# Dense stage inside the edge loop, and the MLP of a pair of groups as three matmuls of 512 columns

**Profiler page.** The page is one execution under the profiler, slowest core; times in us unless marked ns, Lnnn a source line. Parts: engine busy times, 40 slices in busy tenths (PEclk is TensorE's granted clock), DMA queues, the critical chain, the costliest instruction groups (busy, mean ns, idle before and its releaser), DMA issues. The chain is left out here.

```text
span 2209.2 us, 69563 instructions
## 1 busy us (share of the span) xinstructions
PE 1729.1 (78%) x25025; PEld 1219.8 (55%) x25025; DVE 1514.7 (69%) x2769; ACT 688.1 (31%) x1659; POOL 1557.2 (70%) x1688
## 2 busy tenths in 40 slices
PE   5887877788777778787777877878777787777795
PEld 5655555555555555555555555555555555555583
DVE  4766766676667666666666666766667666676577
ACT  3322222232222222222222222222222222222378
POOL 4777777777777777777777777777777777777202
PEclk8899999999999999999999999999999999999895
DMA  9333333433333334333333433333343333333103
GB/s 351 113 112 112 111 112 111 141 112 112 111 113 112 112 110 141 111 112 111 112 110 112 141 113 111 111 112 111 113 140 112 110 112 111 112 110 110 41 1 117
DMA packets 118831, 256.41 MB, mean 116 GB/s; under 512 B 31394, under 2 KB 63740, under 8 KB 118172
## 3 DMA queue, kind: packets, MB, share of 16 engines
q0 software_dynamic: 78496, 211.81, 33.5%
q1 hardware_dynamic: 38732, 34.48, 4.7%
q10 hardware_dynamic: 1584, 9.86, 1.1%
HBM read 243.08 MB, written 12.95 MB: 116 GB/s over the span
## 5 line engine op out<-in xcount | busy, mean ns | idle before, releaser
L482 POOL DMA_INDIRECT xg<-up_table,idx x1612 | 1524.0, 945 | 514.8 <-issue 487.0
L647 PE MATMUL sum_ps<-prod,shot 128*32 128x128 f32 (+1 forms) x12896 | 547.8, 312 | 420.8 <-DVE prod L546 420.8
L647 PEld LDWEIGHTS sum_ps<-prod,shot 128*32 128x32 f32 x12896 | 431.1, 112 | 466.0 <-DVE prod L546 460.3
L540 DVE TENSOR_TENSOR prod<-radial_ps,xg 128x512 f32<-128x512 f32 x403 | 278.6, 691 | 504.4 <-DMA xg<-up_table,idx 494.4
L444 ACT ACTIVATE quarters<-sum_ps 128x256 f32<-128x256 f32 x403 | 154.9, 384 | 1139.1 <-PE sum_ps L647 1134.5
L628 PE MATMUL radial_ps<-m,r 64*128 64x256 f32 x3224 | 475.1, 415 | 0.0
L546 DVE TENSOR_TENSOR prod<-radial_ps,xg 128x768 f32<-128x768 f32 x403 | 382.1, 948 | 0.0
L543 DVE TENSOR_TENSOR prod<-radial_ps,xg 128x768 f32<-128x768 f32 x403 | 382.0, 948 | 0.0
L628 PEld LDWEIGHTS radial_ps<-m,r 64*128 64x128 f32 x3224 | 288.4, 193 | 138.8 <-issue 118.0
L524 DVE TENSOR_TENSOR shot<-shared_ps,sh_all 128x512 f32<-128x512 f32 x403 | 278.8, 692 | 69.4 <-DVE shared_ps L512 43.2
L436 ACT ACTIVATE hid<-mlp_ps 128x512 f32<-128x512 f32 x404 | 241.3, 597 | 250.7 <-PE mlp_ps L612 192.4
(11 more groups left out here) (108 smaller groups left out, 577.3 us busy)
## 6 DMA issues: line engine op xcount, KB each, us to landing
xg<-up_table,idx POOLq DMA_INDIRECT x1612
rbf_t<-in_rbf SPq DMA_DIRECT2D x200, 64.0 KB
xin<-in_x_pairs SPq DMA_DIRECT2D x10, 640.0 KB, 9.2
up_table<-up_out ACTq DMA_DIRECT2D x10, 640.0 KB, 7.7
x_all<-in_x_sets SPq DMA_DIRECT2D x4, 1600.0 KB, 7.2
out<-res SPq DMA_DIRECT2D x48, 128.0 KB, 1.7
sh_all<-in_sh ACTq DMA_DIRECT2D x1, 3232.0 KB, 11.6
dst_i<-in_dst SPq DMA_DIRECT2D x1, 808.0 KB, 6.4
```

Source lines behind the costliest of these rows:

```text
L482: nc.gpsimd.indirect_dma_start(out=xg[:, b, t, :], out_offset=None, in_=up_table[:, :], in_offset=bass.IndirectOffsetOnAxis(ap=idx[:, b, t ...
L540: nc.vector.tensor_tensor(o[:, :, 0:5:4, :], rad[:, :, 0:2 * C].rearrange("p t (s c) -> p t s c", c=C), rows[:, :, 0:C].unsqueeze(2).broad ...
L647: last = nc.tensor.matmul(o, shot[:, b, tile, harmonic, :], terms, start=(tile, harmonic, quarter) in STARTS, stop=(tile, harmonic, quarte ...
```

**Starting point.**

| | us |
|---|---|
| median of three runs | 2212.73 |
| the profiled execution, its own time | 2211.28 |
| span of the profile | 2209.2 |
| TensorE busy | 1729.1 |
| VectorE busy | 1514.7 |
| ScalarE busy | 688.1 |
| GpSimd busy | 1557.2 |
| first and last gather issued at | 48.3 and 2062.1 |
| last product of the edge loop begins at | 2067.80 |

**Task.**

```python
up0 = h0 @ W_up0; up1 = einsum('ncx,cd->ndx', h1, W_up1)        # a row of 256 per node
r = silu(silu(silu(edge_rbf @ M1) @ M2) @ M3)                   # 16 -> 64 per edge
tpw = (r @ M4).reshape(-1, 4, C)                                # C = 64
x0, x1 = up0[snd], up1[snd]                                     # gather by sender
m0e = tpw[:,0]*x0*sh0 + tpw[:,3]*einsum('ecx,ex->ec', x1, sh1)*inv3
m1e = tpw[:,1]*x0*sh1 + tpw[:,2]*x1*sh0
msg0, msg1 = segment_sum(m0e, rcv), segment_sum(m1e, rcv)
A0 = msg0 @ W_lin0; A1 = msg1 @ W_lin1                          # the dense stage begins here
vv = sum(A1*A1, -1)
B0 = Wc0[:,0]*A0 + Wc0[:,1]*A0**2 + Wc0[:,2]*vv + Wc0[:,3]*A0**3 + Wc0[:,4]*A0*vv
B1 = (Wc1[:,0] + Wc1[:,1]*A0 + Wc1[:,2]*A0**2 + Wc1[:,3]*vv) * A1
o0 = B0 @ WB0 + h0 @ Wsc0; o1 = B1 @ WB1 + h1 @ Wsc1            # and ends here
n0 = (o0 - mean) * rsqrt(var + eps) * gamma0 + beta0            # mean, var over all nodes
n1 = o1 * rsqrt(mean(|o1|**2)/3 + eps) * gamma1                 # mean over all nodes
out = layernorm(x + concat(n0, n1))
```

**Patch.** The edge loop is unrolled over eight groups (50 turns). In each turn from the fourth on it also does the dense stage of one chunk of 128 nodes, three turns behind the edges: ScalarE copies the sums out of `acc`, TensorE multiplies by the linear weights, ScalarE and VectorE make the polynomials, TensorE makes the outputs, ScalarE stores them in `o_all` and squares them for the norm. Two of the 49 chunks remain behind the loop. The halves are now the even and the odd nodes. A row of starts is compared with the chunk's last node ahead of the loop; where a group would come late, the loop makes one more pass. A layer of the edge MLP becomes one matmul with a 128-wide block-diagonal weight (32-deep in the first layer) over 512 columns. Indices and harmonics are loaded by halves of a turn rather than whole, and x by chunk and, for the finish, in five parts. The mean and variance of o0 come from per-chunk statistics, and not from a pass over `o_all`; the finish scales and adds x partly inside TensorE (a diagonal matrix and the identity, accumulated), and takes its square roots for two tiles at a time, with eight buffers.

```diff
-                    with sp.Fori(cuts[k + 1], cuts[k + 2]) as i:
-                        for q in range(2):
-                            load(i, q)
-                sp.wait_ge(x_all_loaded, 16 * COMP)
+                        sp.wait_ge(prod_ready, i * UN + h * (UN // 2) - UN // 2)
+                    cols = bass.ds(i * (UN * G) + h * HALF_TILES, tiles)
+                    sp.dma_start(idx_t[:, h, 0:tiles], src[:, cols]).then_inc(idx_loaded[h], 16)
+                    sp.dma_start(sh_t[:, h, 0:tiles, :], sh[:, cols, :]).then_inc(sh_loaded[h], 16)
+                def load_x(j):
+                    if not first(j):
+                        sp.wait_ge(o_ready, j)
+                    sp.dma_start(x_t[:, 0], x_sets[:, :, bass.ds(j * NC, NC)])\
+                      .then_inc(x_loaded, 16)
+                def iteration(i):
+                    for pp in range(UN // 2):
+                        load_rbf(i * (UN // 2) + pp + 2, pp % 2)
+                        if pp == 0 and not first(i, LAG):
+                            load_x(i - LAG)
+                        if pp == 1 and not first(i):
+                            load_edges(i, 1)
...
+                def copy_sums(j, complete):
+                    act.wait_ge(added, complete)
+                    if not first(j):
+                        act.wait_ge(a_ready, j)
+                    nc.scalar.activation(sums[:, :, :].rearrange("p h (s n) -> p h s n", s=2),
+                                         acc[:, :, bass.ds(j * (2 * NC), 2 * NC)].rearrange("p h (n s) -> p h s n", s=2),
+                                         ACT.Identity)\
+                      .then_inc(sums_copied, 1)
+                def copy_a(j, last=False):
+                    act.wait_ge(a_ready, j + 1)
+                    if not first(j):
+                        act.wait_ge(b_ready, j)
+                    nc.scalar.activation(a[:, :, :], linear_ps(last), ACT.Identity)\
+                      .then_inc(a_copied, 1)
+                def polynomials(j):
+                    act.wait_ge(a_copied, j + 1)
+                    nc.scalar.activation(sq[:, :, :], a[:, :, :], ACT.Square).then_inc(squares, 1)
+                    for n, wc in enumerate((wc0, wc1)):
+                        last = nc.scalar.activation(line[:, n, :], a[:, 0, :], ACT.Identity,
+                                                    bias=wc[:, 0:1], scale=wc[:, 1:2])
+                    last.then_inc(lines, 1)
+                def copy_o(j, last=False):
+                    act.wait_ge(o_ready, j + 1)
+                    nc.scalar.activation(o_all[:, :, bass.ds(j * NC, NC)], output_ps(last), ACT.Identity).then_inc(o_copied, 1)
...
+                def measure_o1(j):
+                    act.wait_ge(o_copied, j + 1)
+                    nc.scalar.activation(junk[:, :, :], o_all[:, 1:COMP, bass.ds(j * NC, NC)], ACT.Square,
+                                         accum_out=o1_squares[:, bass.ds(j, 1)]).then_inc(o_measured, 1)
...
+                def step(i, pp):
+                    p = i * (UN // 2) + pp
+                    g = p * 2
+                    dense = not first(i, LAG)
...
+                    if dense and pp == 1:
+                        act.wait_ge(mlp_product, p * 3 + 5)
+                        copy_a(i - LAG)
+                    hidden(p + 1, ring, 1)
...
+                    if dense and pp == 1:
+                        polynomials(i - LAG)
+                    if dense and pp == 3:
+                        act.wait_ge(mlp_product, p * 3 + 6)
+                        copy_o(i - LAG)
...
+                    if dense and pp == 0:
+                        copy_sums(i - LAG, i * UN)
+                    if dense and pp == 3:
+                        measure_o1(i - LAG)
...
+                def iteration(i):
+                    for b in range(UN):
+                        step(i, b)
+                        if not first(i, LAG):
+                            if b == 4:
+                                poly_start(i - LAG)
+                                poly_middle(i - LAG)
+                                poly_end(i - LAG)
+                            if b == 7:
+                                measure_o0(i - LAG)
...
-                        data = (rbf_first if first(i) else rbf_t)[:, q, :]
-                        for n in range(2):
-                            for c in range(2):
-                                for r in range(2):
-                                    last = nc.tensor.matmul(mlp_ps[halves[c], r, n * P:(n + 1) * P],
-                                                            m1v[halves[r], 2 * c + n, :], data[halves[r], :],
-                                                            start=True, stop=True)
+                def layer(p, ring, n):
+                    if n == 0:
+                        data = (rbf_first if first(p, 2) else rbf_t)[:, ring, :]
+                        last = nc.tensor.matmul(mlp_ps[:, :], m1d[:, :], data, start=True, stop=True)
                     else:
-                        pe.wait_ge(mlp_active, i * 6 + q * 3 + n)
-                        pe.sem_inc(tile_gate, 1)
-                        for a in range(2):
-                            for b in range(2):
-                                last = nc.tensor.matmul(mlp_ps[halves[b], a, 0:SETCOLS],
-                                                        wts[halves[a], M2D + n - 1, halves[a]],
-                                                        hid[halves[a], n - 1, b, :], start=True, stop=True)
+                        last = nc.tensor.matmul(mlp_ps[:, :], wts[:, M2D + n - 1, :], hid[:, n - 1, :], start=True, stop=True)
                     last.then_inc(mlp_product, 1)
...
+                def linear(j, last=False):
+                    pe.wait_ge(sums_copied, j + 1)
+                    if not last and not first(j):
+                        pe.wait_ge(o_copied, j)
+                    pe.sem_inc(tile_gate, 1)
+                    o = linear_ps(last)
+                    for h in range(2):
+                        for m in range(2):
+                            weight = (LIN1_LO if h else LIN0_LO, LIN1_HI)[m]
+                            for s in range(2):
+                                done = nc.tensor.matmul(o[halves[s], 2 * h + m, :], wts[:, weight, 0:C],
+                                                        sums[:, h, s * NC:(s + 1) * NC], start=True, stop=True)
+                    done.then_inc(a_ready, 1)
+                def outputs(j, last=False):
+                    pe.wait_ge(b_ready, j + 1)
+                    if last:
+                        pe.wait_ge(x_last_loaded, 16)
+                    else:
+                        pe.wait_ge(x_loaded, j * 16 + 16)
+                    pe.sem_inc(tile_gate, 1)
+                    o = output_ps(last)
+                    for k in range(COMP):
+                        nc.tensor.matmul(o[:, k, :], wts[:, SC1D if k else SC0D, :], x_t[:, 1 if last else 0, k, :],
+                                         start=True, stop=False)
+                        done = nc.tensor.matmul(o[:, k, :], wts[:, WB1D if k else WB0D, :], basis[:, k, :],
+                                                start=False, stop=True)
+                    done.then_inc(o_ready, 1)
...
+                    layer_wait(p + 1, ring, 1)
+                    if dense and pp == 1:
+                        linear(i - LAG)
+                    layer(p + 1, ring, 1)
...
+                    layer_wait(p + 1, ring, 2)
+                    if dense and pp == 3:
+                        outputs(i - LAG)
+                        pe.wait_ge(o_ready, i - LAG + 1)
+                        pe.sem_inc(tile_gate, 1)
+                    layer(p + 1, ring, 2)
+                    radial(p, pp % 2, 1)
                     if not first(g):
...
+                radial(PAIRS - 1, 1, 0)
+                folding(USED - 3, 0)
+                segment_sum(USED - 2, 1)
+                linear(CHUNKS - 2)
+                folding(USED - 2, 1)
+                segment_sum(USED - 1, 2)
+                folding(USED - 1, 0)
+                outputs(CHUNKS - 2)
+                linear(CHUNKS - 1, last=True)
+                outputs(CHUNKS - 1, last=True)
+        nc.gpsimd.dma_reset(range(gathered[0].num, gathered[-1].num + 1))
+        for s in [*gathered, *per_pass]:
             nc.gpsimd.sem_clear(s)
...
-            step(nc.vector.tensor_reduce(part[:, 0:1], sums[:, 0, :], X, ALU.add))
-            step(nc.vector.tensor_reduce(part[:, 1:2], sums[:, 1, :], X, ALU.add))
+            nc.vector.tensor_reduce(part[:, 0:1], o1_squares[:, :], X, ALU.add)
+            step(nc.vector.bn_aggr(part[:, MEAN:VAR + 1], o0_stats[:, :, :].rearrange("p j s -> p (j s)")))
             dve.wait_ge(pe_step, 1)
...
-        def _(act):
-            act.wait_ge(dve_step, 3)
-            for lo, n in ((0, HALF), (C, N - HALF)):
-                nc.scalar.activation(junk[lo:lo + C, 0:n], o_all[lo:lo + C, 0, 0:n], ACT.Square,
```

(212 more changed lines are left out.)

677 lines of the change are left out of this document (281 added, 396 removed).

**Predicted.** The prediction took the edge loop to be bound by GpSimd issuing gathers. Savings of 61 (dense stage), 8 (norm scales), 9 (finish) and 2 (earlier gathers) sum to 80 us: 2212.7 - 80 = 2133 us, range 2112 to 2165 us.

**Outcome.** Faster: a run takes 3.0% less time than it did.

The kernel after takes 2146.2 us, the median of 8 runs (2144.43 to 2149.78), against 2212.79 us for the kernel before in the same runs: ratio 0.9702, 95% interval 0.9691 to 0.9712, so 66.6 us or 3% less. The forecast was 2133 us.

A forecast was written before the change was run, and what follows sets the result against it.

The forecast's parts named there:

- That the gathers pace the loop: Edge loop: GpSimd issues 1612 gathers, one every 1.25 us, 2014 us first to last; the loop keeps its length.
- The price on TensorE and VectorE: Edge loop: about 0.7 us per group added on TensorE, VectorE some 3 us per 40 us, fitting in the slack.
- The rival in which this order delays products until a group takes 5.25 us: Edge loop: TensorE's queue order delays products beyond the buffers, 100 us more, ending near 2233 us; slower given 0.05.
- The stages behind the loop: Behind the edge loop: the dense stage leaving saves 61 us, norm scales fall from 14 to 6 us, saving 8.
- The finish: Last stage, held by VectorE and ScalarE: batching small operations and moving the scaling brings it to about 36 us, saving 9.
- The start of the gathers: Before the edge loop: without the copy of indices, gathers may start 2 us earlier.

**Why the time fell by 66.6 us, and where the forecast missed.**

**The main cause.** The kernel is 66.6 us faster (ratio 0.9702, 0.9691 to 0.9712) because the dense stage no longer stands behind the edge loop. From the last add of edges to the end of the dense stage the profile shows 80.8 us before and 12.5 us after. The loop that took the work in did not grow: GpSimd issues 1612 gathers one every 1.25 us, 2013.8 us before and 2015.0 us after. With the dense work of the turns left out, the kernel took 2142.95 us, so moving it in costs about 3 us, 0.9 us of them in the loop. No run puts the dense stage of the kernel after back behind its loop; that it left is read from the two profiles. The forecast was 2133 us, a gain of 80 us and so 13 us too much.

**That the gathers pace the loop: right.** With three of the four gathers of each group, the kernel before fell to 1805.5 us and the kernel after to 2060.1 us. Work that adds no gather and fits in the other engines' waits cost next to nothing here. I had said that TensorE waits for products in every group. In the kernel before it did so in 72 of the 80 groups between 1000 and 1400 us, 85.8 us in all, which is still more than the price of 0.7 us per group.

**The price on TensorE and VectorE: right in sum, and hidden.** I put the dense work and the wider layers at 0.7 us of TensorE time per group. Measured are 375.5 against 316.6 us busy in each 400 us, or 0.74 us per group. That the sum is so near is partly luck. Without the dense work TensorE was busy 352.7 us, so the three wide layers cost 0.90 us more per pair of groups where I said 0.6, and a dense chunk 2.3 us per eight groups where I said 3. VectorE's work rose by 2.4 us per 40 us where I said 3. With two of the three layers of the MLP made full-width in the kernel before it took 2211.5 us (ratio 0.9995, 0.9985 to 1.0005), so the wide form is no gain by itself. The rival in which this order delays products until a group takes 5.25 us did not come about, but its ground was real. Once a quarter of the gathers is gone, the kernel after needs 4.78 us per group and the kernel before 3.99. Of the 1.0 us per group by which the next limit lay below the gathers' 5.0 us, the change has spent 0.8.

**The stages behind the loop: right in sum.** I gave the dense stage 61 us and the norm scales 8 us of gain, 69 in all; measured are 68.3 and 2.0, or 70.3. The parts differ in part because I drew the border between the two at 2150 us, where the dense stage of the kernel before ends at 2153.6. Also, the stretch between the dense stage and the finish, with the barriers and the clearing behind the loop in it, takes 8.4 us and not 6.

**The finish: the step that failed.** I had the finish fall from 45 to 36 us, because VectorE and ScalarE held it and their small operations were batched. It rose to 50.9 us. The three parts of it, from the two profiles:

| part of the finish, us | before | after |
|---|---|---|
| start to ScalarE's first result | 5.7 | 9.1 |
| first to last result | 35.2 | 28.3 |
| last result to the end | 4.3 | 13.5 |

The middle part, which the batching was for, became 6.9 us shorter. I priced only the engines and left out the stores. In the layout by parity a store covers the 64 partitions of one chunk, where it covered 128 before. Its issue took 597 ns against 332, and from 2130 to 2135 us, most of it behind ScalarE's last result, the stores moved 205 GB/s with the DMA engines 88% busy. With the two stores of a tile merged into one over 128 partitions the kernel took 2140.3 us, and with two stores split by parity, also over 128 partitions, 2140.4 us; both are 6 us less than 2146.2. In the merged form 204 GB/s took 53% of the DMA engines' time, where 89% were needed. So stores over 64 partitions cost 6 us of the 14 to 15 us by which the finish missed, and the finish is more than the whole miss of the forecast.

The Trainium skill, in "SBUF — State Buffer", section "Door 1: The DMA port swizzle", says that partitions 0 to 63 reach only 8 of the 16 ports, with an asymptote of about 218 GB/s. The trace agrees with that figure: in the 5 us windows from 2115 us on the stores stayed at or below 205 GB/s, and those over 128 partitions reached 272.

Of the other 9 us, about 2 are that the middle part became 6.9 us shorter and not 9, and 3.4 are the later first result. TensorE's clock does not explain these 3.4 us: its granted clock was 0.61 in the first 6 us, but 0.50, the lower level of 1.2 GHz, in the whole finish of the kernel before. The timelines show where they lie. VectorE begins its first statistics 2.9 us after the start (2.2 us before), and ScalarE's first result follows 6.2 us later (3.4 us before), because VectorE waits for a second tile, does its statistics and scales `o_all` before it closes the pair. TensorE has six products per tile there in place of four. That reading comes from the traces alone; no run isolates it. About 3 us more lie between the last result and the end, in both forms with 128 partitions too (7.1 us in the merged form, 4.3 before), and their cause stays open.

**The start of the gathers: a small miss.** I counted 2 us for the copies of indices that fell away. The first gather is issued at 48.2 us, and at 48.3 before. It follows ScalarE's first instruction of the loop by 0.7 us in place of 1.8, but that instruction comes at 47.5 us and not at 46.6.

**What to carry to other kernels.**

Where one engine issues at a fixed cadence and all others wait on it, a stage that stands alone behind the loop can be cut into pieces that fit the waits, and is then worth nearly its whole length (68.3 of 80.8 us here); count the busy time it adds per turn against the wait there, since that room is spent only once. When a change alters which partitions hold what, price the transfers again: a store over half the partitions took 1.7 times the DMA time for the same bytes here (89% against 53% busy at 204 GB/s). A finish that batches its arithmetic has to be checked against the stores that follow it.

**What the runs showed of the hardware.**

- A gather of 128 rows of 1 KB costs 946 ns on GpSimd and 0.30 us until the next in every kernel here with four gathers per group, whether TensorE is 79% or 94% busy and VectorE 69% or 75%.
- Stores over 64 partitions moved at most 205 GB/s in the 5 us windows from 2115 us on, and the issue of one grew from 332 to 597 ns; I had taken issue time as fixed.
- TensorE ran the finish at a granted clock of 0.50 throughout in the kernel before, where it was busy 27.4 of 45.2 us. In the kernel after it ran at 1.00 from 2100 to 2125 us, after 5.5 busy us of the first 6: a matmul's record pair took 0.43 us at the start of the finish and 0.22 us later.
